# Broadcasting the second set of gates by four DMAs ahead of the row exchanges

## The chip, the cores and the metric

The kernel runs on one core of a Trainium2 chip. The metric is the device time of one execution in microseconds (us). Three runs of the kernel before took 258.7 to 259.7 us, with a median of 259.57. A profiled execution of the same kernel took 257.53 us.

## The reference

Two transformer layers work on 128 sequences of 32 tokens with 128 features, in f32. Layer 0 is conditioned: from the conditioning row of a sequence come six vectors of 128 features, and two of them are gates, by which the outputs of attention and of the MLP are multiplied before they are added to the residual.

```
tp = (silu(time_emb) @ Wt + bt)[:, None, :]
shift_msa, scale_msa, gate_msa, shift_mlp, scale_mlp, gate_mlp = split(tp, 6)
h = layernorm(x, g1, be1) * (1.0 + scale_msa) + shift_msa
x = x + gate_msa * attention(h)                 # 16 heads of 8
h = layernorm(x, g2, be2) * (1.0 + scale_mlp) + shift_mlp
x = x + gate_mlp * (gelu(h @ W1 + b1) @ W2 + b2)
```

Layer 1 follows on the result: RMS norm with a scale and shift from the same conditioning, attention with one head, an MLP, and no gates.

## The kernel before

The 4096 rows (128 sequences of 32 tokens) lie in SBUF as X, 32 tiles of 128 rows; a tile holds TB = 4 sequences of L = 32 rows. Four tiles make a group, and eight groups (NG) pass through four stages, which the code calls phases: attention of layer 0 (phase 0), MLP of layer 0 (phase 1), attention of layer 1 (phase 2), MLP of layer 1 (phase 3). Each engine has a program of its own that goes through the groups, and semaphores tie the programs together; the order on each engine is the order in which its program is written.

In phase 1 a step of PE for group g is the up projection of g (L1127, eight matmuls of 512 columns) and then the down projection of group g - 1 (L1339, 32 matmuls). The up projection needs h, the normalised and modulated rows with features on the partitions. They come about like this: ACT normalises a group's tiles into xhat (L880); DVE turns 32 x 32 blocks of them into xT (L603); SP stores xT to a scratch in HBM (turned_scratch, L338) and reads it back as hTs by four DMAs (L343), which finishes the transposition; DVE multiplies by the scale into hA (L609); POOL adds the shift and so makes h (L387). The code calls the store and the four reads a row exchange. For a step, DVE turns the rows of group g + 2, takes the statistics of g + 3, makes hA of g + 1, and adds the bias to the down projection of g - 1 (yG, L620). POOL makes h of g + 1, takes the inverse square root for g + 3 (L374), multiplies yG of g - 1 by the gates (L410, function add_gated) and adds the product to X (L412).

The gates are computed once, early on, and stored in HBM (gates_scratch), one row of 32 tiles x 128 features for each of the 4 places of a sequence in a tile and for each of the two gates. The tensor gate in SBUF holds them for all 128 partitions, so that each row of gates_scratch is copied to 32 partitions. For the first set (used in phase 0) that is done in eight pieces of four tiles each (256 KB), between the exchanges of values (Vs to values_scratch to Vx, L304 and L313) of phase 0. For the second set (used in phase 1) it is done in four pieces of eight tiles (512 KB), by spread_gates(1, n, 4) at L296: one DMA with 4 x 32 rows of 4 KB, which first waits for the piece before it. SP issues two of these pieces behind a wait for the weighted values of phase 0 (pv_done, L329), the third behind the first row exchange of phase 1 and the fourth behind the second. POOL waits at its steps 1, 3, 5 and 7 for one more piece each (L525).

All these DMAs are issued by SP, on its own queue, in the order of SP's program. ACT issues the loads of most weights on a queue of its own; the last one (W1_1 and W2_1) goes out at the start of phase 1.

Of the kernel before, what the change touches and what calls it, by code (L numbers as in the profile page):

```python
# [22 lines left out]
D = 128  # L23
NB = 128
L = 32
# [3 lines left out]
TB = P // L  # L29
NT = NB * L // P  # L30
TG = 4
NG = NT // TG
# [26 lines left out]
def build(nc, x, cond, weights, columns, rows, out):  # L59
    with ExitStack() as ctx:  # L60
        def sb(name, shape):
            return ctx.enter_context(nc.sbuf_tensor(name, shape, F32))

        def sem(name):
            return ctx.enter_context(nc.semaphore(name))

        gates_d = nc.dram_tensor("gates_scratch", [TB, 2, NT, D], F32, kind="Internal").ap()
# [5 lines left out]
        gate = sb("gate", [P, 2, NT, D])  # L73
# [68 lines left out]
        gates_in = [sem(f"gates_in{i}") for i in range(2)]  # L142
# [17 lines left out]
        s_ready, s_copied, pv_done = sem("s_ready"), sem("s_copied"), sem("pv_done")  # L160
# [41 lines left out]
        def wait(eng, s, n):  # L202

            if not isinstance(n, int) or n > 0:
                eng.wait_ge(s, n)
# [59 lines left out]
        def _(sp):  # L265
# [25 lines left out]
            def spread_gates(i, n, pieces):  # L291

                size = NT // pieces
                tiles = slice(n * size, (n + 1) * size)
                wait(sp, gates_in[i], 16 * n)
                sp.dma_start(gate[:, i, tiles, :].rearrange("p t d -> p (t d)"),  # L296
                             gates_d[:, i, tiles, :].rearrange("b t d -> b (t d)").unsqueeze(1)
                             .broadcast_to([TB, L, size * D])).then_inc(gates_in[i], 16)
# [21 lines left out]
            for g in range(1, NG):  # L320
# [3 lines left out]
                if g == NG - 2:  # L324
# [1 line left out]
                    sp.wait_ge(q_ready, NG)  # L326
                    at, up0 = W_AT["Wqkv"][0], W_AT["W1_0"][0]
                    sp.dma_start(W[:, at:at + 2 * D], weights[:, up0:up0 + 2 * D]).then_inc(wup_in, 16)
            sp.wait_ge(pv_done, 2 * NG - 1)  # L329
            for n in range(2):  # L330
                spread_gates(1, n, NG // 2)

            def exchange(gg, phase):

# [10 lines left out]

            for n in range(7):
                exchange(NG + 3 + n, 1)
                if n < 2:
                    spread_gates(1, n + 2, NG // 2)
            for g in range(NG - 1):  # L350
                if g < 5:
                    exchange(3 * NG + 3 + g, 3)
# [10 lines left out]
        def _(pool):  # L363
# [141 lines left out]
            def mlp(phase):  # L505
                def step(g, p):
                    gg = phase * NG + g
                    first = isinstance(g, int) and g == 0
                    if phase == 1 and first:
                        power(gg + 3, 1 - p)  # L510
                        add_shift(gg + 2, p, phase, g)
                        pool.wait_ge(gates_in[0], 16 * NG)
                        add_gated(0, 7)
                        return
                    if first:
                        add_shift(gg + 2, p, phase, g)
                    elif not (isinstance(g, int) and g == 1) and (phase == 1 or g < NG - 1):
                        add_shift(gg + 1, 1 - p, phase, g - 1)
                    if phase == 1:
                        power(gg + 3, 1 - p)  # L520
                    elif known(g, 0, 5):
                        power(gg + 3, 1 - p, NG)
                    if phase == 1:
                        if p == 1:
                            pool.wait_ge(gates_in[1], 8 * (g + 1))  # L525
                        add_gated(1, g - 1)
                        if isinstance(g, int) and g == NG - 1:
                            add_shift(gg + 2, p, phase, g)
                    else:
                        keep(phase, g, p)  # L530
                return step
# [957 lines left out]
```

## Time and profile before

| | us |
|---|---|
| median of three runs | 259.57 |
| profiled execution, its own time | 257.53 |
| profiled execution, span of its instructions | 255.7 |
| PE busy | 234.8 (92%) |
| DVE busy | 167.4 (65%) |
| ACT busy | 158.9 (62%) |
| POOL busy | 154.0 (60%) |

The span runs from the first to the last instruction of the profiled execution; its own time holds 1.8 us more. A busy share says how much of the span an engine had work, and is a mean over stages that differ. The chain of waits is followed back from the last instruction, at each step to what released it; 63% of it are PE's and 14% are DMAs. In the timeline, a row is a run of like instructions with its start and its time, and in brackets the idle time ahead of it with the engine and line that ended it.

### The profile page before, as it was taken

How to read it: one execution, taken by the hardware profiler on the slowest of the kernel's cores; microseconds unless marked ns; L12 is line 12 of the kernel's file. 1: busy time of each engine (PE TensorE's matmuls, PEld its weight loads, DVE VectorE, ACT ScalarE, POOL GpSimd, SP SyncE). 2: the span in 40 equal slices, each digit the busy share in tenths (PEclk: the TensorE clock that was granted, in tenths of full speed). 3: DMA queues.
4: the chain of work that ended last, by engine and by line, in shares of the span. 5: the costliest groups of instructions: out<-in, count | busy, mean ns of one | idle time of the engine just before them, and what ended most of it. 6: DMA issues, size and time to landing. Idle time of an engine off the chain costs nothing.

```text
span 255.7 us, 10124 instructions
## 1 busy us (share of the span) xinstructions
PE 234.8 (92%) x3871; PEld 174.5 (68%) x3871; DVE 167.4 (65%) x519; ACT 158.9 (62%) x396; POOL 154.0 (60%) x173
## 2 busy tenths in 40 slices
PE   5999899999999997997499999988988999999995
PEld 5776687687787774873447777856655577777775
DVE  7898899889989994524534656367789355663102
ACT  5469877768867669463251566797876575554340
POOL 4586747585695697537154567998787535553310
PEclk9999999999999999999959999999999999999999
DMA  6933433433464313423323212100000034323112
GB/s 192 326 119 90 136 119 97 136 107 122 122 202 133 112 44 93 167 72 120 109 65 102 75 62 82 41 3 6 1 3 3 0 98 152 110 96 122 41 44 82
DMA packets 25804, 24.32 MB, mean 95 GB/s; under 512 B 2608, under 2 KB 19760, under 8 KB 25776
## 3 DMA queue, kind: packets, MB, share of 16 engines
q1 hardware_dynamic: 24912, 21.70, 26.9%
q10 hardware_dynamic: 864, 2.24, 2.8%
q8 instruction: 18, 0.29, 0.6%
q14 instruction: 10, 0.08, 0.1%
HBM read 14.63 MB, written 7.73 MB: 87 GB/s over the span
## 4 chain that ended last, share of the span: by engine, by line
PE 63%; DMA 14%; SPq 5%; issue 5%; POOL 5%; DVE 3%; ACT 2%; POOLq 0%; DVEq 0%; ACTq 0%
PE y_trio L1339 15%; DMA turned_scratch<-xT 8%; PE pair L1127 7%; PE bank L1127 4%; PE bank L1205 4%; PE y_trio L1127 4%; PE pair L1175 3%; PE y_trio L1187 3%; POOL h L387 3%; PE bank L1095 3%; PE y_trio L1226 3%; PE bank L1346 3%; PE bank L1155 3%; DMA hTs<-turned_scratch 2%; PE pair L1142 2%
## 5 line engine op out<-in xcount | busy, mean ns | idle before, releaser
L880 ACT ACTIVATE xhat<-X,shift,rstd 128x128 f32 (+1 forms) x88 | 36.9, 484 | 45.1 <-POOL shift L376 45.1
L1339 PEld LDWEIGHTS y_trio<-W,Kx 128*128 128x128 f32 x496 | 57.7, 192 | 6.7 <-issue 6.7
L1339 PE MATMUL y_trio<-W,Kx 128*128 128x128 f32 x496 | 58.1, 275 | 0.0
L387 POOL TENSOR_TENSOR h<-hA,B 128x512 f32<-128x512 f32 x31 | 32.4, 1047 | 41.5 <-DVE hA L609 33.4
L374 POOL TENSOR_TENSOR rstd<-v_sb,minus_half 128x4 f32<-128x4 f32 x24 | 24.5, 1019 | 13.8 <-DVE v_sb L586 8.0
L1127 PE MATMUL pair<-h,W 128*128 128x512 f32 x62 | 31.1, 622 | 0.0
L395 POOL TENSOR_TENSOR Ss<-Sc,smax 128x512 f32<-128x512 f32 x16 | 16.8, 1049 | 18.3 <-DVE smax L638 18.3
L603 DVE STREAM_TRANSPOSE xT<-xhat 128x512 f32<-128x512 f32 x12 | 8.5, 710 | 29.4 <-ACT xhat L880 18.5
L1127 PE MATMUL bank<-h,W 128*128 128x512 f32 x30 | 17.0, 649 | 7.5 <-POOL h L387 6.1
L410 POOL TENSOR_TENSOR yG<-yG,gate 128x512 f32<-128x512 f32 x16 | 20.3, 1270 | 5.3 <-DVE yG L620 4.6
L412 POOL TENSOR_TENSOR X<-X,yG 128x512 f32 (+1 forms) x16 | 20.7, 1295 | 2.2 <-POOL yG L410 1.8
L1127 PEld LDWEIGHTS pair<-h,W 128*128 128x128 f32 x62 | 12.1, 199 | 14.5 <-issue 14.5
L958 ACT ACTIVATE Kx<-pair,col 128x512 f32<-128x512 f32 x32 | 20.3, 676 | 1.5 <-PE pair L1127 1.5
L566 DVE BATCH_NORM_STATS2 stats<-X 128x6 f32<-128x128 f32 (+1 forms) x96 | 20.2, 273 | 0.0
L1175 PE MATMUL y_trio<-Kx,Qs 32*32 32x128 f32 x512 | 18.4, 273 | 0.1
L1175 PE MATMUL pair<-Kx,Qs 32*32 32x128 f32 x512 | 17.4, 271 | 0.4 <-issue 0.4
L1205 PEld LDWEIGHTS bank<-Vx,PT 128*32 128x32 f32 x1024 | 12.0, 109 | 7.6 <-issue 3.4
L1205 PE MATMUL bank<-Vx,PT 128*32 128x36 f32 x1024 | 14.7, 200 | 2.5 <-DVE Ss L646 0.9
L628 DVE TENSOR_TENSOR X<-y_trio,xg 128x512 f32<-128x512 f32 x7 | 4.8, 692 | 17.7 <-PE y_trio L1339 17.7
L595 DVE TENSOR_TENSOR hA<-bank,A 128x512 f32<-128x512 f32 x19 | 12.8, 675 | 5.4 <-PE bank L1095 5.4
L620 DVE TENSOR_TENSOR yG<-y_trio,row 128x512 f32<-128x512 f32 x16 | 10.8, 674 | 7.6 <-PE y_trio L1226 3.9
L1127 PE MATMUL y_trio<-h,W 128*128 128x512 f32 x30 | 15.7, 605 | 0.0
(171 smaller groups left out, 502.5 us busy)
## 6 DMA issues: line engine op xcount, KB each, us to landing
turned_scratch<-xT SPq DMA_DIRECT2D x12, 256.0 KB, 2.0
hTs<-turned_scratch SPq DMA_DIRECT2D x48, 64.0 KB, 2.0
values_scratch<-Vs SPq DMA_DIRECT2D x8, 288.0 KB, 2.2
Vx<-values_scratch SPq DMA_DIRECT2D x32, 72.0 KB, 3.1
gate<-gates_scratch SPq DMA_DIRECT2D x8, 256.0 KB
gate<-gates_scratch SPq DMA_DIRECT2D x4, 512.0 KB
out<-X SPq DMA_DIRECT2D x7, 256.0 KB, 2.3
Kx<-Ks SPq DMA_DIRECT2D x24, 64.0 KB, 2.2
```

Source lines behind the costliest of these rows:

```text
L374: pool.tensor_tensor(rstd[:, p, :], v_sb[:, p, :], minus_half[:, :], ALU.pow).then_inc(pool_chain, 1)
L387: pool.tensor_tensor(by_seq(h[:, p, :]), by_seq(hA[:, p, :]), B[:, seqs(gg)].unsqueeze(2).broadcast_to([P, GB, L]), ALU.add).then_inc(h_re ...
L395: pool.tensor_tensor(by_seq(Ss[:, half, 1, :]), by_seq(Sc[:, :]), smax[:, 1, :].unsqueeze(2).broadcast_to([P, TB * HQ, L]), ALU.subtract). ...
L410: pool.tensor_tensor(by_tile(yG[:, :]), by_tile(yG[:, :]), gate[:, phase, at, :], ALU.mult).then_inc(xg_ready, 1)
L412: pool.tensor_tensor(X[:, at, :], X[:, at, :], by_tile(yG[:, :]), ALU.add).then_inc(x_updated, 1)
L566: last = dve.bn_stats(stats[:, t, :], X[:, x_tile(gg, t), :])
L880: last = act.activation(to, from_, ACT.Identity, bias=shift[:, p, t:t + 1], scale=rstd[:, p, t:t + 1])
L958: act.activation(gT[:, p, n, :], bank[2 + n][:, :], ACT.Gelu, bias=bias).then_inc(g_ready, 1)
L1127: last = pe.matmul(bank[2 + n][:, :], w(f"W1_{phase // 2}", n), h[:, p, :], start=True, stop=True)
L1175: last = pe.matmul(bank[4 + odd(b)][at:at + L, P * (b % TB):P * (b % TB + 1)], Qs[rows_of, p, L * b:L * (b + 1)], Kx[rows_of, p, :, L * b: ...
L1205: last = pe.matmul(to, PT[:, odd(b), from_:from_ + L], Vx[:, p, :, at_v(b, n):at_v(b, n) + VW], start=True, stop=True)
L1339: last = pe.matmul(y[t // 2][:, P * t:P * (t + 1)], gT[:, p, n, P * t:P * (t + 1)], w(f"W2_{phase // 2}", n), start=(n == 0), stop=(n == N ...
```

## The change

The second set of gates is no longer copied in four pieces of eight tiles. Four DMAs copy it instead, one for each place b of a sequence in a tile: the whole row of 32 x 128 values of gates_scratch for b goes to the 32 partitions of b. All four are issued directly behind the last exchange of values of phase 0, without a wait for pv_done and without waits for each other, and the two pieces between the row exchanges go. POOL waits once, at step 1, for all four.

```diff
-            sp.wait_ge(pv_done, 2 * NG - 1)
-            for n in range(2):
-                spread_gates(1, n, NG // 2)
+            for b in range(TB):
+                sp.dma_start(gate[L * b:L * (b + 1), 1, :, :].rearrange("p t d -> p (t d)"),
+                             gates_d[b, 1, :, :].rearrange("t d -> (t d)").unsqueeze(0)
+                             .broadcast_to([L, NT * D])).then_inc(gates_in[1], 16)
...
             for n in range(7):
                 exchange(NG + 3 + n, 1)
-                if n < 2:
-                    spread_gates(1, n + 2, NG // 2)
...
                     if phase == 1:
-                        if p == 1:
-                            pool.wait_ge(gates_in[1], 8 * (g + 1))
+                        if isinstance(g, int) and g == 1:
+                            pool.wait_ge(gates_in[1], 16 * TB)
                         add_gated(1, g - 1)
```

SP's queue, from the last Vx load of phase 0 to the third store of phase 1, before (gate is the tensor of the gates, turned_scratch and hTs are the two sides of a row exchange; lines of before):

```order
L313 DMA Vx<-values_scratch 32x4x144 [waits pv_done,v_stored1]
L313 DMA Vx<-values_scratch 32x4x144 x3
L296 DMA gate<-gates_scratch 128x1x1024 [waits pv_done]
L296 DMA gate<-gates_scratch 128x1x1024 [waits gates_in1]
L338 DMA turned_scratch<-xT 128x512 [waits hT_ready]
L343 DMA hTs<-turned_scratch 32x4x128 [waits t_stored]
L343 DMA hTs<-turned_scratch 32x4x128 x3
L296 DMA gate<-gates_scratch 128x1x1024 [waits gates_in1]
L338 DMA turned_scratch<-xT 128x512 [waits t_loaded,hT_ready]
L343 DMA hTs<-turned_scratch 32x4x128 [waits t_stored]
L296 DMA gate<-gates_scratch 128x1x1024 [waits gates_in1]
L338 DMA turned_scratch<-xT 128x512 [waits t_loaded,hT_ready]
```

The same place now (lines from here on are one higher for what stands behind the new loop):

```order
L313 DMA Vx<-values_scratch 32x4x144 [waits pv_done,v_stored1]
L313 DMA Vx<-values_scratch 32x4x144 x3
L330 DMA gate<-gates_scratch 32x4096 x4
L339 DMA turned_scratch<-xT 128x512 [waits hT_ready]
L344 DMA hTs<-turned_scratch 32x4x128 [waits t_stored]
L344 DMA hTs<-turned_scratch 32x4x128 x3
L339 DMA turned_scratch<-xT 128x512 [waits t_loaded,hT_ready]
L344 DMA hTs<-turned_scratch 32x4x128 [waits t_stored]
```

The four gate DMAs stand together behind the last Vx load, wait for nothing, and no gate DMA is left between the exchanges; the exchanges keep their order and their waits.

POOL's program at step 1 of phase 1 and in step 3, before (h is the up projection's input, yG and X the gated sum; L525 belongs to the wait for gates_in1):

```order
L376 TENSOR_TENSOR shift<-mk,rstd 128x4 [waits pool_chain]
L410 TENSOR_TENSOR yG<-yG,gate 128x512 [waits y_used,gates_in1]
L412 TENSOR_TENSOR X<-X,yG 128x512 [waits xg_ready]
...
L525 ISA
L410 ISA [waits y_used,gates_in1]
L410 REGISTER_ALU
L410 TENSOR_TENSOR yG<-yG,gate 128x512
```

The same places now (lines one lower here):

```order
L375 TENSOR_TENSOR shift<-mk,rstd 128x4 [waits pool_chain]
L409 TENSOR_TENSOR yG<-yG,gate 128x512 [waits y_used,gates_in1]
L411 TENSOR_TENSOR X<-X,yG 128x512 [waits xg_ready]
...
L409 ISA [waits y_used]
L409 REGISTER_ALU
L409 TENSOR_TENSOR yG<-yG,gate 128x512
```

The wait for the gates stays at step 1, where it is now for all four DMAs, and is gone from the later steps; POOL's order of work is the same.

## Rows read from the trace of the kernel before

**Rows 1.** Page, DMA issues: out<-in, queue, operation, count, KB each, median us to landing.

```profile
turned_scratch<-xT SPq DMA_DIRECT2D x12, 256.0 KB, 2.0
...
gate<-gates_scratch SPq DMA_DIRECT2D x4, 512.0 KB
```

**Rows 2.** Chain that ended last, whole span: start us, us, what.

```profile
105.65 5.77 DMA turned_scratch<-xT
...
114.81 7.49 DMA turned_scratch<-xT
...
125.72 7.17 DMA turned_scratch<-xT
```

**Rows 3.** Timeline of SP, 84 to 142 us: start us, us, instruction.

```profile
87.22 1.76 SPq L313 DMA_DIRECT2D Vx<-values_scratch  x4
93.89 8.62 SPq L296 DMA_DIRECT2D gate<-gates_scratch  x2
...
132.91 1.73 SPq L343 DMA_DIRECT2D hTs<-turned_scratch  x4
```

**Rows 4.** Windows: us, PE, PEld, DVE, ACT, POOL busy, PEclk, DMA share, GB/s.

```profile
7.50:10.50 3.00, 2.61 (x20) 2.18 (x19) 2.13 (x8) 0.81 (x2) 1.18 (x3) 1.00 1.01 314
...
98.00:101.00 3.00, 1.83 (x8) 1.07 (x8) 0.64 (x2) 2.99 (x6) 2.84 (x5) 1.00 0.25 98
...
127.96:134.48 6.52, 6.52 (x8) 2.69 (x9) 2.29 (x8) 3.48 (x7) 3.75 (x4) 0.54 0.21 65
```

**Rows 5.** Waits of PE, 105 to 162 us: us in total, times, longest.

```profile
PE bank L1127 <- POOL h L387: 6.1, 4, 3.5
```

**Rows 6.** Timeline of PE, 105 to 165 us: up (L1127) and down projections (L1339).

```profile
111.56 3.73 PE L1339 MATMUL y_trio<-W,Kx 128*128 128x128 f32 x32
117.15 1.12 PE L1127 MATMUL bank<-h,W 128*128 128x512 f32 x2 [1.86 <-POOL h L387]
...
120.68 3.73 PE L1339 MATMUL y_trio<-W,Kx 128*128 128x128 f32 x32
127.96 2.07 PE L1127 MATMUL bank<-h,W 128*128 128x512 f32 x2 [3.54 <-POOL h L387]
...
149.71 3.73 PE L1339 MATMUL y_trio<-W,Kx 128*128 128x128 f32 x32
...
156.72 3.73 PE L1339 MATMUL y_trio<-W,Kx 128*128 128x128 f32 x32
```

**Rows 7.** DMA issues, and timeline of ACT's queue: one row copied to 128 partitions.

```profile
row<-rows ACTq DMA_DIRECT2D x1, 384.0 KB, 6.8
...
4.09 0.45 ACTq L865 DMA_DIRECT2D row<-rows  x1
```

**Rows 8.** Timeline of ACT, 105 to 135 us: the normalisation at step 1.

```profile
108.97 1.65 ACT L880 ACTIVATE xhat<-X,shift,rstd 128x128 f32 x4 [3.81 <-POOL shift L376]
```

**Rows 9.** Timeline of DVE, 104 to 166 us: a turn and the multiplications into hA.

```profile
111.45 0.71 DVE L603 STREAM_TRANSPOSE xT<-xhat 128x512 f32<-128x512 f32 x1 [2.43 <-DMA turned_scratch<-xT]
...
114.99 0.69 DVE L609 TENSOR_TENSOR hA<-hTs,A 128x512 f32<-128x512 f32 x1 [2.08 <-DMA hTs<-turned_scratch]
...
136.49 0.69 DVE L609 TENSOR_TENSOR hA<-hTs,A 128x512 f32<-128x512 f32 x1 [2.10 <-DMA hTs<-turned_scratch]
...
144.02 0.69 DVE L609 TENSOR_TENSOR hA<-hTs,A 128x512 f32<-128x512 f32 x1 [0.31 <-DVE stats L566]
...
151.24 0.69 DVE L609 TENSOR_TENSOR hA<-hTs,A 128x512 f32<-128x512 f32 x1
...
158.07 0.69 DVE L609 TENSOR_TENSOR hA<-hTs,A 128x512 f32<-128x512 f32 x1
```

**Rows 10.** Timeline of POOL, 104 to 166 us: the first product with the second gates.

```profile
109.16 1.27 POOL L410 TENSOR_TENSOR yG<-yG,gate 128x512 f32<-128x512 f32 x1 [0.47 <-DVE yG L620]
```

**Rows 11.** Tile Vx, 85 to 97 us: time of its DMAs to landing.

```profile
DMA to landing us min/median/max: 2.9/3.0/3.2
```

**Rows 12.** Timeline of PE, 90 to 97 us: the first reader of the last Vx.

```profile
93.08 0.77 PE L1205 MATMUL bank<-Vx,PT 128*32 128x36 f32 x64
```

## The prediction

> **What bounds the kernel now.** I began with the page's list of DMA issues. A store of an xT tile (turned_scratch<-xT, 256 KB) lands in a median of 2.0 us; a piece of the second gates is 512 KB, and there are four [rows 1]. Then I read the chain of waits for pieces that are longer than that. Three stores stand in it with 5.77, 7.49 and 7.17 us [rows 2], at 105.65, 114.81 and 125.72 us: the first three exchanges of the second stage (the MLP of layer 0). The timeline of SP says what was ahead of them on the same queue. The first two gate pieces are issued from 93.89, the second waiting for the first to land (8.62 us for the pair) [rows 3]; the third piece stands in the queue right ahead of the second store, and the fourth right ahead of the third.
>
> Why a piece holds up a store is in the windows: from 98 to 101 us, with nothing but a gate piece in flight, the DMA engines are busy 0.25 of the time and move 98 GB/s, so four of the sixteen work; from 7.5 to 10.5 us, with loads on all of them, it is 1.01 and 314 GB/s [rows 4]. A store needs all its parts, and those on the four engines stand behind the piece.
>
> Then PE. In this stage its idle time is 6.1 us in four waits, all for POOL's h [rows 5], which waits for hA, which waits for hTs. The timeline of PE shows the two large ones, 1.86 us ahead of 117.15 and 3.54 us ahead of 127.96 [rows 6]. After the second the granted clock is 0.54 of 2.4 GHz for the stretch 127.96 to 134.48, so nearly all at 1.2 GHz [rows 4], and that block of matmuls takes 6.52 us where the one before it took 120.68 - 117.15 = 3.53 us [rows 6].
>
> The period of the stage without a stall is read between the last two down projections: 156.72 - 149.71 = 7.01 us [rows 6]. From the one at 111.56 to the one at 156.72 there are five periods, 35.05 us at that pace, and they took 45.16. So 10.11 us are lost here, and PE is what bounds the stage otherwise.
>
> **The change part by part.**
>
> *The wait on pv_done and the waits between pieces go.* SP now issues four gate DMAs right behind the last Vx load, whose issue ended at 87.22 + 1.76 = 88.98 us [rows 3]. The bytes are the same, 4 x 524,288 = 2.10 MB. The pair of rows 3 took 8.62 us where 524 KB at 98 GB/s are 5.3, so I allow 3 us for issue and landing: the data then end at 92.0 + 2.10 MB / rate. The rate of this form (each 32 partitions, 16 KB a partition, all from one row of HBM) is not in the trace. From above it is bounded by 314 GB/s, which gives 98.7 us. From below the row copied to 128 partitions (row<-rows, 384 KB) landed in 6.8 us [rows 7], with other loads queued ahead: 393 KB / 6.8 us = 58 GB/s, which gives 128.2 us. I take the upper end: that copy too reads one short row for all partitions, and, issued at 4.09 and landed some 6.8 us later [rows 7], it ran in the window of 314 GB/s, and the outer dimension of the new DMAs is 32, not 4. At 153 GB/s or more the data end before the first store at 105.65, and nothing is behind them.
>
> On the number of engines: rows 4 show four at work for a DMA whose outer dimension is 4. The Trainium skill, "DMA: Bandwidth & Descriptors", section "Rules for kernel authors", says that a leading broadcast dimension of c copies, c under 16, keeps the whole DMA on at most c engines; the trace agrees (0.25). By that rule the new form gets 16. The page "SBUF — State Buffer" of the Trainium skill, section on the DMA port swizzle, speaks against the form: 32 partitions reach 8 of 16 ports, 189 GB/s where it was measured. The estimate from it is 92.0 + 11.1 = 103.1 us, still ahead of the store, so the sum stays and only the margin shrinks; no run here shows it.
>
> *The stores.* The first goes out at 105.65 as before (xT waits for nothing that moves) and lands at 107.65 instead of 111.42. DVE then no longer waits for it (2.43 us at 111.45). What is late next is xhat, which ACT ends at 108.97 + 1.65 = 110.62 [rows 8]. Turn and statistics took 114.99 - 2.08 - 111.45 = 1.46 us [rows 9], so hA starts at 110.65 + 1.46 = 112.1, provided that hTs are there: in the third exchange hA began 136.49 - 132.91 = 3.58 us after the store had landed [rows 3, 9], hence 107.65 + 3.58 = 111.2, there in time. From hA to PE's next block it is 117.15 - 114.99 = 2.16 us [rows 6, 9]: h is ready at 114.3. PE is busy until 111.56 + 3.73 = 115.3 [rows 6]. So the 1.86 us go, with 1.0 us in hand.
>
> *The steps after it.* The loop of DVE, POOL and ACT goes from hA to hA in 7.22 and 6.83 us where no gate was in the way (144.02, 151.24, 158.07) [rows 9]. At worst it falls behind PE by 0.21 us a step over four steps, 0.84 in all, against the 1.0 in hand. So the 3.54 us go as well, and with them the slow block, since PE has no wait of that size left. The last down projection then starts at 111.56 + 35.05 = 146.6 instead of 156.72.
>
> *POOL's wait.* Four pieces asked for one after the other become one wait for all 64 counts ahead of the first product with the second gates, which ran at 109.16 [rows 10]. Behind it on POOL stand the sum into X and the next h, for which PE waits. With data ending at 98.7 it costs nothing.
>
> *The last Vx load.* The gate DMAs follow it closely. Vx copies land 2.9 to 3.2 us after their issue [rows 11], the last at about 88.6 + 3.0 = 91.6; the matmuls that read them start at 93.08 [rows 12], so 1.5 us are in hand. The gates stand behind them on the queue; if they double the landing it costs 1.5 us, else nothing. I take nothing.
>
> **Sum.** 10.1 us less. The profiled execution took 257.53 us, which gives 247.4; the median of the runs is 2.04 us above that execution, so the predicted time is 259.57 - 10.1 = 249.5 us.
>
> **The rivals.**
>
> *The DMAs still run at about 98 GB/s* (the change does not do what it says: four engines still, or another limit of that size). The data end at 92.0 + 21.4 = 113.4, the first store at about 114.1. From there to PE's block it was 117.15 - 111.42 = 5.73 us, so PE goes on at 119.8, has its next down projection at 123.4, and four periods later the last one at 151.4: a gain of 5.3 us, 254.3. For it: the rate of today's pieces. Against it: the outer dimension.
>
> *The loop becomes the bound.* If each of the five periods is the loop's 7.22 and the 1.0 us are not in hand, 1.05 plus some 0.4 us of restarts are lost: a gain of 8.7, 250.9. For it: 7.22 is above 7.01; against it: the last period ran at 6.83.
>
> *Slower: the common row.* If all the DMA engines read the same 16 KB and queue up at its place in HBM, the gates become one long block at the head of SP's queue, the first store stands behind the whole of it, and POOL with it. It turns to a loss below the rate at which the last down projection starts at 156.72: store landed at 119.4, data ended at 118.7, 2.10 MB in 26.7 us, 79 GB/s. At the 58 GB/s of rows 7 the store lands at 128.9, PE resumes at 134.6 with a slow block (6.52 instead of 3.53), and the last down projection starts at 134.6 + 6.5 + 28.0 = 169.1: 12.4 us lost, 272.0. For it: 58 GB/s is all that row by itself proves. Against it: its 6.8 us hold the wait behind other loads on the same queue, and the total beside it was 314.
>
> *No gain*: the exchanges are late for another reason than the pieces. Against it: the page's median of 2.0 us.
>
> **How the numbers follow.** Full gain (9.5 to 10.5 us) 0.78; loop bound 0.07; about 98 GB/s 0.07; slower 0.05; no change 0.03. A change under 0.5% (1.3 us) cannot be told from none. Faster is 0.78 + 0.07 + 0.07 = 0.92, same 0.03, slower 0.05. The three runs of before lie within 1.0 us, so the likeliest case alone is 248.0 to 250.5; the range reaches down to the profiled execution's 247.4 and up to the 98 GB/s case, 254.3.
>
> **What would show it.** Right: the three stores at about 2 us in the chain or gone from it, DMA near full in some 7 to 11 us from 90 us on, PE without waits for h between 111 and 157, a granted clock of 1.0 there, and the last down projection of the stage 10 us earlier. Wrong: gate traffic still going after 105.65, a wait of POOL for the gates ahead of L410's first product of the stage, PE idle ahead of 93 us for Vx, or each block of up projections waiting some tenths for h.

## The result, and the profile after

The changed kernel takes 255.41 us (median of four runs, 254.52 to 256.31), the kernel before beside it 259.44 us. The ratio is 0.9849, with an interval of 0.9809 to 0.989: faster by 4.0 us where 10.1 were forecast, and outside the range. The profiled execution took 256.31 us with a span of 254.4 us, against 257.53 and 255.7 before. So these two executions lie only 1.2 us apart; the steps are compared stage by stage, not by their spans.

**The stores are free.** The timeline of SP after the change, 84 to 131 us (start us, us, instruction):

```profile
90.86 1.82 SPq L330 DMA_DIRECT2D gate<-gates_scratch  x4
113.39 0.34 SPq L339 DMA_DIRECT2D turned_scratch<-xT  x1
115.42 1.74 SPq L344 DMA_DIRECT2D hTs<-turned_scratch  x4
119.34 0.34 SPq L339 DMA_DIRECT2D turned_scratch<-xT  x1
121.37 1.73 SPq L344 DMA_DIRECT2D hTs<-turned_scratch  x4
```

From a store to the reads that wait for it are 2.03 us, twice, where the chain before had 5.77 and 7.49 [rows 2]. That the first store goes out at 113.39 us instead of 105.65 has to do with PE, below. All four gate DMAs are out at 92.68 us.

**PE nevertheless comes to this stage late.** First the place before the change, from the timeline of PE, 90 to 112 us; L1301 is the first up projection of the stage, L1205 the last weighting of values:

```profile
92.11 1.04 PE L1301 MATMUL y_trio<-h,W 128*128 128x512 f32 x2
...
96.42 0.77 PE L1205 MATMUL bank<-Vx,PT 128*32 128x36 f32 x64
...
99.17 1.10 PE L1127 MATMUL bank<-h,W 128*128 128x512 f32 x2 [1.39 <-ACT Kx L958]
...
104.47 3.82 PE L1339 MATMUL y_trio<-W,Kx 128*128 128x128 f32 x32
```

The timeline of PE after the change, 90 to 164 us; L1300 and L1204 are L1301 and L1205 of before, L1126 and L1338 the other up projections and the down projections:

```profile
94.11 1.03 PE L1300 MATMUL y_trio<-h,W 128*128 128x512 f32 x2
...
98.39 0.60 PE L1204 MATMUL bank<-Vx,PT 128*32 128x36 f32 x44
104.02 0.57 PE L1204 MATMUL bank<-Vx,PT 128*32 128x36 f32 x20 [5.03 <-issue]
...
105.43 1.91 PE L1126 MATMUL bank<-h,W 128*128 128x512 f32 x2
...
112.21 3.82 PE L1338 MATMUL y_trio<-W,Kx 128*128 128x128 f32 x32
...
119.30 3.73 PE L1338 MATMUL y_trio<-W,Kx 128*128 128x128 f32 x32
...
137.66 1.12 PE L1126 MATMUL bank<-h,W 128*128 128x512 f32 x2 [0.36 <-POOL h L386]
...
145.20 1.12 PE L1126 MATMUL bank<-h,W 128*128 128x512 f32 x2 [0.27 <-POOL h L386]
...
155.75 3.73 PE L1338 MATMUL y_trio<-W,Kx 128*128 128x128 f32 x32
```

In the middle of 64 equal matmuls, which ran without a break before, PE stands still for 5.03 us behind the 44th. Nothing that the profile shows as a releaser ends that pause: the row says "issue". Then the clock is low, and the pair of up projections that took 1.10 us at this place before takes 1.91. The windows show both (us, busy time of PE, PEld, DVE, ACT, POOL, PEclk, DMA share, GB/s); the first one also shows how fast the gates move:

```profile
94.00:101.00 7.00, 4.99 (x127) 3.12 (x125) 5.04 (x17) 5.70 (x11) 5.99 (x7) 1.00 1.05 222
...
104.00:109.00 5.00, 4.98 (x32) 3.21 (x33) 1.47 (x3) 0.77 (x2) 1.05 (x1) 0.52 0.01 3
```

All sixteen DMA engines are full and move 222 GB/s, where loads before moved 314 at the same share [rows 4]. After the pause the granted clock is 0.52 of 2.4 GHz, so nearly all at 1.2 GHz.

The waits of PE, whole span (us in total, times, longest), carry the pause as their largest entry, and what is left of the waits for POOL's h in the MLP stage is 0.6 us where it was 6.1 [rows 5]:

```profile
PE bank L1204 <- issue: 5.0, 1, 5.0
...
PE bank L1126 <- POOL h L386: 0.6, 2, 0.4
```

The chain of waits no longer holds any store of the first three exchanges; in their place it holds the pause (start us, us, what):

```profile
98.45 0.54 PE bank L1204 x42
98.99 5.03 issue
104.02 0.57 PE bank L1204 x20
```

**The balance of the two profiled executions.** The first matmuls on h of that stretch, L1301 before and L1300 now, start at 92.11 and 94.11 us. Of these 2.0 us, 1.9 are there before the gate DMAs are issued (the last Vx load goes out at 89.08 where it was 87.22), and 1.5 are a longer wait for Kx in stage one (2.1 against 0.6); the experiments e10 and e11 below, with the same program up to there, wait 0.4 and 0.8 for it, so this is a difference from run to run. From there to the first down projection of the MLP stage (104.47 before, 112.21 now) it takes 18.10 us instead of 12.36, 5.74 more. That splits into +5.43 around the pause, -1.14 because a wait for Kx of 1.39 us falls into the pause, +1.48 from the slow clock, and -0.03 ahead of the pause. From the second down projection to the last of the stage it is 36.45 us (119.30 to 155.75), where it was 45.16: 8.71 less. The rest gives 0.3 less. Sum: 2.0 + 5.74 - 8.71 - 0.3 = -1.3, the difference of the spans.

**What else moved as the prediction had it.** POOL's first product with the second gates waits for DVE alone, as before [rows 10]. Timeline of POOL after the change:

```profile
116.90 1.26 POOL L409 TENSOR_TENSOR yG<-yG,gate 128x512 f32<-128x512 f32 x1 [0.47 <-DVE yG L619]
```

### The profile page after: what moved, and what is told of

Read it like the earlier page. It is cut to its first block, busy times and chain, and to the rows that moved or that the text cites. A ratio compares the mean times of both kernels' runs of the same rounds, so it can differ in the third digit from the quotient of the medians.

```text
span 254.4 us, 10119 instructions
## 1 busy us (share of the span) xinstructions
PE 233.3 (92%) x3871; PEld 174.4 (69%) x3871; DVE 167.6 (66%) x519; ACT 158.7 (62%) x396; POOL 154.2 (61%) x173
## 4 chain that ended last, share of the span: by engine, by line
PE 61%; issue 9%; DVE 8%; POOL 7%; DMA 5%; SPq 5%; ACT 2%; DVEq 1%; POOLq 1%; ACTq 1%
PE y_trio L1338 15%; PE pair L1126 8%; PE bank L1126 4%; PE bank L1204 4%; PE y_trio L1126 4%; PE pair L1174 3%; PE bank L1094 3%; POOL h L386 3%; PE y_trio L1186 3%; PE bank L1345 3%; PE y_trio L1225 3%; PE bank L1154 2%; PE pair L1141 2%; POOL rstd L373 2%; DVE stats L565 2%
## 5 line engine op out<-in xcount | busy, mean ns | idle before, releaser
L1338 PEld LDWEIGHTS y_trio<-W,Kx 128*128 128x128 f32 x496 | 57.7, 192 | 6.4 <-issue 6.4
L1338 PE MATMUL y_trio<-W,Kx 128*128 128x128 f32 x496 | 58.1, 275 | 0.0
L1126 PE MATMUL pair<-h,W 128*128 128x512 f32 x62 | 29.8, 598 | 0.0
L1204 PE MATMUL bank<-Vx,PT 128*32 128x36 f32 x1024 | 15.3, 202 | 9.0 <-issue 5.0
L1204 PEld LDWEIGHTS bank<-Vx,PT 128*32 128x32 f32 x1024 | 12.4, 110 | 14.3 <-issue 9.3
L1126 PEld LDWEIGHTS pair<-h,W 128*128 128x128 f32 x62 | 11.8, 195 | 13.4 <-issue 13.4
L1126 PE MATMUL bank<-h,W 128*128 128x512 f32 x30 | 16.7, 641 | 0.6 <-POOL h L386 0.6
L934 ACT ACTIVATE Sc<-y_trio 128x512 f32<-128x512 f32 x16 | 9.6, 598 | 9.9 <-PE y_trio L1174 9.9
```

The source lines that it names most:

```text
L1126: last = pe.matmul(bank[2 + n][:, :], w(f"W1_{phase // 2}", n), h[:, p, :], start=True, stop=True)
L1204: last = pe.matmul(to, PT[:, odd(b), from_:from_ + L], Vx[:, p, :, at_v(b, n):at_v(b, n) + VW], start=True, stop=True)
L1338: last = pe.matmul(y[t // 2][:, P * t:P * (t + 1)], gT[:, p, n, P * t:P * (t + 1)], w(f"W2_{phase // 2}", n), start=(n == 0), stop=(n == N ...
```

## What could have stopped PE

The page's list of DMA queues has two called "instruction": q8 with 18 packets of 16 KB, and q14 with 10 of 8 KB, none of which starts between 72 and 117 us after the change. One of q8's stands near the place of the pause. Before the change, with a window on 93.0 to 95.5 us, the DMA view shows it and hardly anything else in flight (queue, packets, MB, share of 16 engines):

```profile
q1 hardware_dynamic: 4, 0.02, 6.0%
q8 instruction: 1, 0.02, 2.4%
```

After the change the packet at this place of the program lies between 100 and 103 us, at the end of the gate data:

```profile
q1 hardware_dynamic: 45, 0.38, 58.1%
q8 instruction: 1, 0.02, 2.9%
```

Its record starts at 93.67 us before and at 101.42 after: 1.56 and 7.31 us behind L1301 or L1300. It ends at 102.80, and PE goes on at 104.02.

Theory A: the packet carries PE's next instructions; it stands on a DMA engine that is full of gate data, and PE, which has used up what it had, stands still. In three forms: A1, what delays it is the size of the packets ahead (16 KB each); P, a packet of up to 4 KB does no harm; F, it stands behind everything that has already been issued to its engine, so that the pace of issuing decides. Rival B: the pause has another cause (the position of the code, a wait that the trace doesn't show), and the burst only happens to lie there. Theory L is about the other miss, 8.71 instead of 10.11 us in the MLP stage: the steps of DVE, POOL and ACT in their counted loop are slower than the written-out ones from which the prediction took its 7.22 and 6.83 us.

## The experiments

Three sets of four kernels ran; each ratio is against the kernel before on the same chip, whose medians were 260.50, 258.82 and 259.16 us.

| kernel | median us | ratio (interval) | packet starts, us | behind the up projection, us | pause of PE, us |
|---|---|---|---|---|---|
| changed kernel | 255.41 | 0.9849 (0.9809 to 0.989) | 101.42 | 7.31 | 5.03 |
| e1: issued in the stage before | 253.94 | 0.9771 (0.9692 to 0.985) | 99.58 | 1.65 | none |
| e2: before, with a burst added | 266.17 | 1.022 (1.0104 to 1.0335) | 100.92 | 7.33 | 5.03 |
| e3: 16 DMAs, rows of 4 KB | 248.75 | 0.9565 (0.9492 to 0.9638) | 95.30 | 2.89 | 0.65 |
| e4: two of four issued early | 250.80 | 0.9666 (0.9585 to 0.9748) | 95.52 | 2.99 | 0.65 |
| e5: 8 DMAs, rows of 8 KB | 254.38 | | 99.74 | 7.23 | 5.01 |
| e6: e3 with written-out steps | 248.25 | 0.9622 (0.9558 to 0.9686) | 95.44 | 2.53 | 0.38 |
| e7: new form at the old places | 249.62 | 0.968 (0.961 to 0.9749) | 93.19 | 0.85 | none |
| e8: old form at the new place | 257.60 | 0.9976 (0.9942 to 1.0011) | 94.52 | 1.78 | 0.23 |
| e9: 4 DMAs, rows of 4 KB | 253.69 | 0.9823 (0.9767 to 0.9879) | 99.88 | 6.63 | 4.48 |
| e10: each DMA waits for the one before | 249.44 | 0.9674 (0.9616 to 0.9731) | 93.73 | 1.62 | none |
| e11: the wait on pv_done kept | 248.97 | 0.9643 (0.9588 to 0.9698) | 94.09 | 1.65 | none |
| e12: e6, first gates wide too | 248.01 | 0.961 (0.9567 to 0.9652) | 94.88 | 2.65 | 0.65 |

The packet is the instruction packet above, from the records of each kernel's trace, and the up projection the one on h that is L1301 in the kernel before (there: 93.67 us, 1.56 behind, no pause). Read by the two last columns, the table is already most of the answer: without a pause the packet is at most 1.65 us behind, and in every kernel with a long one it is more than 6 us behind. Each long pause is 2.15 to 2.30 us shorter than that distance (7.31 - 5.03, 7.33 - 5.03, 7.23 - 5.01, 6.63 - 4.48), so that, by an estimate from these, the kernel before with its 1.56 us had only some 0.7 us in hand.

### Is the burst the cause?

**e2** puts the burst into the kernel before: the four wide DMAs at the new place, into a spare tile that nobody reads, beside the four gate pieces of before. It does more work than the kernel needs.

```diff
+            for b in range(TB):
+                sp.dma_start(spare[L * b:L * (b + 1), :],
+                             gates_d[b, 1, :, :].rearrange("t d -> (t d)").unsqueeze(0)
+                             .broadcast_to([L, NT * D])).then_inc(spare_in, 16)
             sp.wait_ge(pv_done, 2 * NG - 1)
```

> The kernel before, with the burst of four wide DMAs added at the same place, into a spare tile that nobody reads; the gates themselves come as in the kernel before. It does extra work, and is no candidate. Theory A: the same pause of about 5 us of PE inside the last weighting of values, plus a second in which the first gate pieces queue behind the burst: 263 to 268. Theory B (not the burst): no pause, 259 to 261.

Timeline of PE in e2:

```profile
97.91 0.60 PE L1212 MATMUL bank<-Vx,PT 128*32 128x36 f32 x44
103.54 0.57 PE L1212 MATMUL bank<-Vx,PT 128*32 128x36 f32 x20 [5.03 <-issue]
```

The same pause, to the hundredth, behind the same 44th matmul, in a kernel whose other code is that of before. B falls: the place in the code is there without the change too, and it takes the burst to make PE stop at it.

**e1** moves the four DMAs one stage of exchanges earlier, one behind each of four groups of phase 0.

```diff
+                if 2 <= g < 6:
+                    gate_row(g - 2)
...
-            for b in range(TB):
-                sp.dma_start(gate[L * b:L * (b + 1), 1, :, :].rearrange("p t d -> p (t d)"),
...
```

> The four wide gate DMAs are issued one at a time behind the K exchanges for groups 3 to 6 of the first stage, so none is in flight when PE leaves its loop. Theory A (the burst holds up the load of PE's next instructions: in the changed kernel PE stands still for 5.03 us at 98.99 with nothing to wait for, and the instruction queue's 16 KB load, at 93.67 before, came at 101.42): the pause of 5 us and the slow-clock stretch after it go, the last down projection of the stage comes 8.5 to 10 us earlier than before, time 249 to 251. Theory B (the pause has another cause than the burst, such as the missing wait on pv_done or the order of the program): the pause stays and the time is 254 to 256. A third possibility: the DMAs now delay the exchanges of the first stage, each by up to the 2.4 us that 512 KB took in the burst (214 GB/s); then waits of PE for Kx or Vx grow and the time lies above 252.

The pause is gone, yet the ratio is 0.9771, little below the 0.9849 of the changed kernel. The waits of PE in e1 say why (us in total, times, longest):

```profile
PE bank L1207 <- DMA Kx<-Ks: 4.6, 4, 1.6
```

Before the change this wait was 0.6 us; the gate data now stand ahead of the exchanges of stage one. The same bytes have no free place there either.

**e11** leaves the changed kernel as it is and puts back the one wait that it had dropped.

```diff
+            sp.wait_ge(pv_done, 2 * NG - 1)
             for b in range(TB):
```

> The changed kernel with the wait on pv_done kept ahead of its four DMAs: the burst starts at about 94 to 95 instead of 91 to 92. In the kernel before, the load of PE's next instructions came at 93.67, ahead of that. Theory F and theory P: the load is ahead of the burst, no pause of 5 us; the next load (97.78 before) is held up until about 104, where PE still has the instructions of the step at hand or pauses a little; the burst ends at about 104.5 and the first store at 105.65 is not held up: 248.5 to 251. If the pause has to do with something else than a load caught behind the burst, it stays: 254 to 256.

SP now issues the gates from 94.21 us, and the instruction packet starts at 94.09, ahead of them. Timeline of PE in e11:

```profile
96.72 0.77 PE L1205 MATMUL bank<-Vx,PT 128*32 128x36 f32 x64
...
104.77 3.82 PE L1339 MATMUL y_trio<-W,Kx 128*128 128x128 f32 x32
```

The 64 matmuls are whole again, the down projection starts at 104.77 where it started at 112.21, and the time is 248.97 us. With e2 this settles that the burst does it: the same four DMAs, issued 1.8 us behind the up projection instead of 3.3 us ahead of it (94.21 - 92.44, 94.11 - 90.86), no longer stop PE. They are not quite free there: the first store takes 3.27 us to its reads (105.95 to 109.22) instead of 2.03, and the five periods between the second and the last down projection take 37.01 us (111.86 to 148.87) where the changed kernel has 36.45. The next instruction packet is late in e11 (104.01 us, where it was 97.78 before), and PE does not stop for it: not each late packet costs time.

### Packet size, or all that was issued before?

**e3** cuts each of the four DMAs into four with rows of 4 KB, at the same place.

```diff
+                for n in range(4):
+                    tiles = slice(n * NT // 4, (n + 1) * NT // 4)
+                    sp.dma_start(gate[L * b:L * (b + 1), 1, tiles, :].rearrange("p t d -> p (t d)"),
+                                 gates_d[b, 1, tiles, :].rearrange("t d -> (t d)").unsqueeze(0)
+                                 .broadcast_to([L, NT * D // 4])).then_inc(gates_in[1], 16)
```

> The changed kernel, with each of its four DMAs cut into four of 8 tiles: 16 DMAs, rows of 4 KB instead of 16 KB a partition, the same bytes in the same place on the queue. Theory A1 (an instruction load waits for a few packets that the DMA engine has already taken, so the size of a packet counts: 1.23 us a 16 KB packet, some 0.3 us a 4 KB packet): the pause shrinks from 5 us to 0 to 1.5 us, time 249 to 252. Theory A2 (it waits until the whole burst has drained): the pause stays at 4 to 6 us, time 254 to 256.

Timelines of SP and of PE in e3:

```profile
89.34 8.59 SPq L332 DMA_DIRECT2D gate<-gates_scratch  x16
```

```profile
96.69 0.60 PE L1206 MATMUL bank<-Vx,PT 128*32 128x36 f32 x44
97.95 0.40 PE L1206 MATMUL bank<-Vx,PT 128*32 128x36 f32 x20 [0.65 <-issue]
```

By the trace's records the data still go until 101.7 us, but the packet comes through at 95.30, and the pause is 0.65 us. That fits A1 and P (small packets) as well as F: sixteen DMAs take SP 8.59 us to issue, so that not all stood there when the packet came.

**e4** issues two of the wide DMAs in phase 0 and two at the new place.

```diff
+                if 2 <= g < 4:
+                    gate_row(g - 2)
...
-            for b in range(TB):
...
+            for b in (2, 3):
+                gate_row(b)
```

> Two of the four wide DMAs are issued in the first stage, behind the K exchanges for groups 3 and 4, and two stay at the changed kernel's place. The burst is 1 MB and drained 4.9 us earlier, at about 97. Theory A2 (the load waits for the end of the burst): the instruction load starts at about 97 instead of 101.4, and the pause is 0 to 1 us: 249 to 251.5. Theory A1 (it waits for a few 16 KB packets already taken, about 5 us from its request at about 95.5, but not past the end of the burst): the same. Theory B: the pause stays at 5 us, 254 to 256. It tells A from B and, with the 4 KB run, how the pause goes with the bytes.

The packet starts at 95.52 us, when 63 of the 64 gate packets have started; the last of them ends at 96.62. Half a burst ends earlier and so does the wait for the packet, though the gate packets are 16 KB each.

**e5** lies between e3 and the changed kernel: eight DMAs with rows of 8 KB (as e3, with `range(2)`).

> The changed kernel with each of its four DMAs cut into two of 16 tiles: rows of 8 KB. By theory A1 the load of PE's next instructions waits for some four packets of the DMA engine that it uses: 5.75 us late with 16 KB packets (1.23 us each), 1.33 us late with 4 KB packets (0.32 us each), and PE has about 0.7 us in hand (pauses of 5.03 and 0.65 us). So with 8 KB packets (0.62 us) it comes 2.5 to 2.9 us late, the pause is 1.8 to 2.2 us, and the time 1.2 to 1.6 us above that of the 4 KB rows (plus what a slow clock costs if the pause is long enough for it): 250 to 251.5. If instead there are two kinds of behaviour and only the 16 KB rows wait for the end of the burst, the pause is as with 4 KB (0.65) or as with 16 KB (5.03).

Timeline of SP, and of PE, in e5:

```profile
89.48 3.69 SPq L332 DMA_DIRECT2D gate<-gates_scratch  x8
```

```profile
102.43 0.57 PE L1206 MATMUL bank<-Vx,PT 128*32 128x36 f32 x20 [5.01 <-issue]
```

The full pause with packets of half the size: A1 falls. The four runs took 254.81, 254.69, 249.83 and 254.06 us. They are too far apart for a ratio. In one of them the loss stayed away; it wasn't the profiled one, and why is open.

**e9** and **e10** separate P and F. e9 keeps four DMAs, issued at once, but gives them rows of 4 KB, from a copy of the gates in HBM with gaps between the rows. e10 keeps the rows of 16 KB, but lets each DMA wait until the one before has landed.

```diff
+                sp.dma_start(gate[L * b:L * (b + 1), 1, :, :].rearrange("p (n t) d -> p n (t d)", n=4),
+                             gates_p[b, :, 0:NT // 4, :].rearrange("n t d -> n (t d)").unsqueeze(0)
+                             .broadcast_to([L, 4, NT // 4 * D])).then_inc(gates_in[1], 16)
```

```diff
             for b in range(TB):
+                wait(sp, gates_in[1], 16 * b)
```

> The changed kernel's four DMAs at their place, issued just as early and as closely, but with rows of 4 KB: their source is a second copy of the gates in HBM with a gap behind every 8 tiles, made by one small DMA in the first stage, so that a row of 16 KB becomes four of 4 KB. With 8 KB rows the pause stayed at 5.01 us, so the wait does not go with the size of a packet (theory A1 as worded fell). What is left: theory P (rows up to 4 KB let an instruction load in between, larger ones do not): pause 0 to 0.7 us, time 248 to 250. Theory F (the instruction load stands behind everything that was already issued to its DMA engine; the 16 DMAs of 4 KB rows were issued over 8.6 us and so were never far ahead, the four large ones all within 1.8 us): pause 5.0 us as in the changed kernel, the load at the end of the burst, time 254 to 256.

> The changed kernel's four DMAs with rows of 16 KB, each issued only once the one before it has landed. Theory F: at most one DMA of 512 KB (2.4 us) is ahead of the instruction load, so it is 0 to 2.4 us late and PE pauses 0 to 1.7 us; the gates end some 4 x 4.3 us after 89.5, near 107, the first store is held up by up to 2.5 us, most of it in hand: 248.5 to 251. Theory P: the load waits for the 16 KB packets in flight, the same here; this run tells F from P only together with the 4 KB rows in four DMAs. If the pause is still 5.0 us, both fall.

e9, timelines of SP and PE:

```profile
90.42 1.86 SPq L336 DMA_DIRECT2D gate<-gates_padded  x4
```

```profile
102.63 0.39 PE L1210 MATMUL bank<-Vx,PT 128*32 128x36 f32 x20 [4.48 <-issue]
```

e10, the same two:

```profile
89.17 15.00 SPq L331 DMA_DIRECT2D gate<-gates_scratch  x4
```

```profile
96.42 0.77 PE L1205 MATMUL bank<-Vx,PT 128*32 128x36 f32 x64
```

The trace of e9 has 512 packets of 4 KB, as e3 has, of 0.32 us each; all the same the pause is 4.48 us where e3 has 0.65. P falls. In e10, 16 KB packets in a slow sequence cost nothing, but the packet meets only the tail of one DMA there: it starts at 93.73 us, when 29 of the first DMA's 32 packets are through, and the second DMA is issued at 94.95.

What is left is F. When the instruction packet starts, 121 of the 128 gate packets have started in the changed kernel, 125 of 128 in e2, 63 of 64 in e4 and 236 of 256 in e5, so that nearly all that had been issued is ahead of it. In e3 it is 245 of 512, and by 93.02 us, 0.61 us behind the up projection, SP had issued eight of the sixteen DMAs, 256 packets. e9 fits less well: 418 of 512 have started, and its data go on until 102.77 us. The records name no DMA engine, so F is the reading that is left over, and not shown engine by engine.

### Form or place?

**e7** keeps the places and waits of before and changes only the form: each piece becomes four DMAs of 32 partitions.

```diff
+                if i == 1:
+                    for b in range(TB):
+                        sp.dma_start(gate[L * b:L * (b + 1), i, tiles, :].rearrange("p t d -> p (t d)"),
+                                     gates_d[b, i, tiles, :].rearrange("t d -> (t d)").unsqueeze(0)
+                                     .broadcast_to([L, size * D])).then_inc(gates_in[i], 16)
+                    return
```

> The kernel before, with its four pieces of 8 tiles at their old places and with their old waits, each as four DMAs of 32 partitions with 4 KB rows: only the form is changed, not the place. Theory (a piece on four engines holds up the store behind it; on 16 engines at 214 GB/s it is through in 2.5 us instead of 5.3): the three stores land in 3 to 4.5 us instead of 5.8 to 7.5, PE's wait of 3.5 us and the slow block are gone or nearly so, the pause by instructions stays away, and the time is 250.5 to 253. Rival (the place on the queue is what counts): 257 to 260.

Timeline of SP in e7:

```profile
111.75 0.34 SPq L344 DMA_DIRECT2D turned_scratch<-xT  x1
114.45 1.74 SPq L349 DMA_DIRECT2D hTs<-turned_scratch  x4
116.24 3.00 SPq L298 DMA_DIRECT2D gate<-gates_scratch  x4
```

The store behind a piece takes 2.70 us to the reads instead of 7.49, and PE doesn't notice. 249.62 us: the form alone brings what the change as a whole didn't.

**e8** is the other half: the four DMAs of the old form (outer dimension 4) at the new place, without waits.

```diff
+            size = NT // 4
+            for n in range(4):
+                tiles = slice(n * size, (n + 1) * size)
+                sp.dma_start(gate[:, 1, tiles, :].rearrange("p t d -> p (t d)"),
...
```

> The changed kernel's place, with the old form: four pieces of 8 tiles issued directly behind the last V exchange without waits, each on four DMA engines with 4 KB rows. By the 98 GB/s of four engines the gates end near 113, the first store of the second stage lands at about 114 and holds up one step by some 4.5 us; the other two stores are free. By the prediction's rival that is a gain of 5.3 us less 1.4 for the loop's overhead: 254 to 256.5. No pause of 5 us by instructions, as packets are 4 KB; if the instruction load uses one of the twelve idle engines, none at all.

Chain, and timeline of PE, in e8:

```profile
106.09 10.26 DMA turned_scratch<-xT
```

```profile
122.10 2.07 PE L1128 MATMUL bank<-h,W 128*128 128x512 f32 x2 [6.37 <-POOL h L388]
```

At the DMA share of 0.26 and the 104 GB/s that the window from 97 to 101 us has, the data last beyond the first store (322 of their 512 packets lie ahead of 106 us), which then takes 10.26 us; PE waits 6.37 us once, with the slow clock behind it, instead of two smaller times. 257.6 us, not told apart from before (0.9942 to 1.0011), and above what was expected of it (254 to 256.5): the reads behind the store go out at 116.36 us where the expectation had the store land at about 114, and the slow block that follows, 5.46 us from 122.10 to the next down projection where the later blocks take 3.44, was not priced. The pause "issue" is 0.23 us here: the packet is 1.78 us behind, and it takes 1.85 us instead of the 0.96 of before.

### The other 1.4 us: the counted loop

**e6** is e3 with the steps of DVE, POOL and ACT in phase 1 written out for all eight groups. Without that, DVE and POOL have two written out, four in a counted loop and two written out, and ACT one, six and one.

```diff
-            group_steps(pool, mlp(1), first=2, turns=2)
+            group_steps(pool, mlp(1), first=8, turns=0)
...
-            group_steps(act, mlp(1))
+            group_steps(act, mlp(1), first=8, turns=0)
```

> The changed kernel with 4 KB rows, and the steps of the second stage written out on DVE, POOL and ACT instead of running in a counted loop (PE keeps its loop). Theory L (what kept the stage at 7.25 to 7.63 us a step instead of 7.01 is the loop's own overhead on DVE, POOL and ACT: hA to hA takes 7.54, 7.65 and 7.53 us inside the counted loop and 7.23 and 6.83 after it): hA to hA becomes 6.8 to 7.2 us throughout, PE has no wait for h in the stage, and the time falls by 1.0 to 1.5 us against the 4 KB rows: 247.3 to 247.8. Rival (the exchange itself is what is late): hA to hA stays at 7.5 us, no gain, 248.7; longer programs may also load instructions more often.

hA in the changed kernel (timeline of DVE); the steps at 127.86 to 143.04 are in the loop, the last two are not:

```profile
127.86 0.69 DVE L608 TENSOR_TENSOR hA<-hTs,A 128x512 f32<-128x512 f32 x1 [0.31 <-DVE stats L565]
...
135.51 0.69 DVE L608 TENSOR_TENSOR hA<-hTs,A 128x512 f32<-128x512 f32 x1 [0.34 <-DVE stats L565]
...
143.04 0.69 DVE L608 TENSOR_TENSOR hA<-hTs,A 128x512 f32<-128x512 f32 x1 [0.31 <-DVE stats L565]
...
150.27 0.69 DVE L608 TENSOR_TENSOR hA<-hTs,A 128x512 f32<-128x512 f32 x1
...
157.10 0.69 DVE L608 TENSOR_TENSOR hA<-hTs,A 128x512 f32<-128x512 f32 x1
```

The intervals are 7.65, 7.53, 7.23 and 6.83 us. Timeline of PE in e6, second and last down projection of the stage:

```profile
112.31 3.73 PE L1340 MATMUL y_trio<-W,Kx 128*128 128x128 f32 x32
...
147.34 3.73 PE L1340 MATMUL y_trio<-W,Kx 128*128 128x128 f32 x32
```

35.03 us for the five periods, where e3 takes 36.43 (111.83 to 148.26) and the changed kernel 36.45. L holds: written out, the loop keeps up with PE's 7.01 us, and the stage takes what the prediction had for it. The medians of e3 and e6 (248.75 and 248.25) were taken on two chips and differ by 0.5 us; their ratios overlap, so what the 1.4 us are worth in the whole time stays open.

**e12** is e6 with the first set of gates in the wide form as well, four DMAs for each piece of phase 0.

> A candidate for the fastest: the 16 DMAs of 4 KB rows, the steps of the second stage written out on DVE, POOL and ACT, and the eight pieces of the first gate set also as four DMAs of 32 partitions (2 KB rows) each. By the 4 KB unrolled run (248.25) and PE's waits for Kx and Vx in the first stage (0.8 to 1.5 us in a run), 247 to 248.3. If SP's extra issues (4 x 0.45 us per group) delay the V exchanges instead, 248.5 to 251.

It takes 248.01 us (247.41 to 248.47), the lowest median of all, 0.961 of before (0.9567 to 0.9652) and below the changed kernel; from e6 it cannot be told apart by these runs. Its pause is still 0.65 us. Whether it would lose that too with e11's wait wasn't tried.

## Why the prediction was wrong, point by point

- **The bound of the stage, and its 10.11 us of loss: right.** With the steps written out (e6) the five periods take 35.03 us, against 35.05 in the prediction.
- **The stores: right.** 2.03 us each, and the waits for h shrink from 6.1 to 0.6 us. That the first goes out 7.74 us late is PE's lateness; in e3 it goes out at 105.92 us, against 105.65 in the prediction. The slow block of that stage is gone; its granted clock is 1.00 from 119.3 to 155.8 us.
- **The rate of the gates: a wrong end taken, without a cost for the stores.** The prediction took 314 GB/s and an end at 98.7 us; by the records the last gate packet ends at 103.05. 2.10 MB in the 10.58 us from 92.47 are 198 GB/s. The Trainium skill, "SBUF — State Buffer", in its section on the port swizzle, has 32 partitions reach half of the ports, with 189 GB/s measured and about 218 as a limit. The trace's 198 lies between the two, and the estimate from that page in the prediction (103.1 us) was the better one; but four such DMAs ran at once here, with 222 GB/s from 94 to 101 us, and no run shows that the ports set the rate. The data end ahead of the store in either case.
- **POOL's wait: right**, nothing.
- **The last Vx load, the step that failed.** Of what the burst could hold up besides the stores and POOL, the prediction named the Vx load alone, gave it at most 1.5 us and took nothing. Vx was indeed in time: the 64 matmuls start at 98.39 without a wait. But the list of traffic was short by one entry, the instruction packets, which the page's list of queues shows. That entry cost 5.43 us around the pause and 1.48 in the slow clock after it, less the 1.14 that another wait gave back and the 0.03 ahead of it: 5.74. Of this the prediction had nothing, neither in the sum nor among the rivals. The Trainium skill, "Runtime: NRT & Kernel Launch", section "Instruction fetch mechanics", says that an engine's instructions are fetched in blocks of 16 KiB through a DMA queue of its own and that this is mostly hidden. The trace agrees on the size for the packets of q8, and on "hidden" for the kernel before, whose 64 matmuls of the same place ran without a break; behind 2.1 MB of other data PE stood still for 5.03 us.
- **The steps after it: the mechanism was right, the size of one term wrong.** The prediction let the loop fall behind PE by 0.21 us a step from 7.22 us, and held that against 1.0 in hand. The intervals in the counted part are 7.65 and 7.53, and PE's periods 7.25, 7.63 and 7.54 instead of 7.01: 1.4 us lost. The rows had it: 144.02 - 136.49 = 7.53 [rows 9]. It was passed over because its first multiplication had waited for a DMA, so that the two intervals behind it, outside the loop, were taken for all. The rival with the loop as bound had 8.7 us of gain for the stage, and 8.71 is what came out there. So close it is by luck: the rival added up five periods of 7.22 us and some 0.4 us of restarts, and the loss came in three periods of 7.25 to 7.63.
- **The rival at 98 GB/s left out a term.** e8 has its form and moved the gates at 86 GB/s over all (2.10 MB from 90.99 to 115.24 us). The rival has 39.84 us for the five periods of the stage (111.56 to 151.4), e8 took 43.59 (112.00 to 155.59): its data ended at 115.24 us instead of 113.4, and the rival counted no slow block behind its wait.
- **The offset from the profiled execution to the median.** The prediction carried 2.04 us from the one to the other. For e11 the profiled execution took 249.32 us with a median of 248.97, so that this offset isn't a constant. That e11's 248.97 lies so near the predicted 249.5 is then luck: its stage lost some 2 us to the loop and the held store (37.01 us instead of the prediction's 35.05), and the rest is put down to this offset, which no run tests.

What the change would have brought without the pause is read from e11, the same kernel with one wait more: a ratio of 0.9643 (0.9588 to 0.9698), against 0.9849 (0.9809 to 0.989). The change brought less than half of that because it moved the burst ahead of an instruction packet that, by the table above, PE needed some 2.2 us behind that up projection.

## What to carry to other kernels

Before a large transfer is moved into a "free" stretch, list everything that uses the DMA engines there, the instruction queue of the page included, and look where its packets stand relative to the new issue: in this kernel the packet that came just behind the issue was the late one. The 2.1 MB here were better issued in sixteen DMAs over 8.59 us (a pause of 0.65 us) or each behind the one before (none) than all within 1.8 to 3.7 us (4.48 to 5.03 us), even though nothing in the kernel waited for them at that place. And before a transfer is moved at all, its form may be tried alone: e7 kept the old places and had a ratio of 0.968 (0.961 to 0.9749). And a period that is to hold for a counted loop is read inside the loop, not from the steps written out beside it.

## What the runs showed of the hardware

- An instruction packet of 16 KB came late when much data had been issued before it: it started 7.31 us behind L1300 with 2.1 MB issued in 1.82 us, 2.89 us behind L1302 with the same bytes issued over 8.59 us, 1.56 us behind L1301 with nothing in flight. In all nine kernels with a pause PE went on 1.2 to 1.5 us after the packet's end (102.80 and 104.02 in the changed kernel). That the packet carries PE's instructions, and that it queues behind the data on one DMA engine, is inferred from this; the records name no engine.
- A pause of some 5 us costs more than itself: the granted clock was 0.52 for the 5 us after it, and the work to the first down projection took 1.48 us longer.
- A counted loop cost time here: the same steps took 7.53 to 7.65 us in the loop of DVE, POOL and ACT, and kept pace with PE's 7.01 written out. How this divides among the three engines wasn't measured.
- Open: which DMA engine served the packet, and why one run of e5 kept clear of the loss.
